# Rotary rows, norms, gates and weight loads moved between engines in a fused attention and expert layer

### What does this kernel compute?

```python
c_kv = x @ W_kv_down                                   # x: 32 x 256 x 128
k_rope = rotary(c_kv @ W_k_rope)                       # 32 columns
q_rope = rotary(x @ W_q_rope)
scores = q @ k.T per head (16 heads of 8) + q_rope @ k_rope.T
w = softmax(causal(scores / sqrt(40)))
x = layernorm(x + (w @ v) @ W_o)
top2 = two largest of softmax(x @ Wg), divided by their sum
moe = sum of top2 gates * (gelu(x @ Wu[e]) @ Wd[e])    # 8 experts, 128 -> 256 -> 128
x = layernorm(x + gelu(x @ W1) @ W2 + moe)
```

### What does the change do?

- The rotary rows: ScalarE rounds the sum straight into `rope_rows` (three copies a batch), VectorE subtracts into its low rows (two instructions a batch); the tile `roped` and its DMAs are gone.
- The norms: adding epsilon and the normalising itself go from VectorE to GpSimd; the last batch is stored in two halves.
- The gates: both come from a tanh of half the gap, in place of an exponential, a sum and a reciprocal; the expert numbers are compared as integers.
- The six loads of the wide weights are issued from ScalarE's queue, and x turned is loaded batch by batch. The bfloat16 identity is made on GpSimd.
- All lists of steps are arranged anew: VectorE takes 13 in place of 7 of the 36 `split_hidden` steps, and stands with them, `rotate` and `spread_rope` at other places.

```diff
...
             def split_rope(n, j):
-                engine.wait_ge(*made["add_rope", n, 0])
                 engine.wait_ge(*made["round_rope", n, 0])
-                if n >= 2:
-                    engine.wait_ge(st_rope[n - 2][LO], ROPE_STACKED[LO])
-                engine.tensor_tensor(roped[LO][:, n % 2, :], rope_sum[:, :], roped[HI][:, n % 2, :], ALU.subtract
+                rows = rope_rows[:, n % 2]
+                engine.tensor_tensor(rows[2 * DR:3 * DR, 0, :], rope_sum[0:DR, :], rows[0:DR, 0, :], ALU.subtract
                                      ).then_inc(semaphores["split_rope"], 1)
+                engine.tensor_tensor(rows[0:DR, 1, :], rope_sum[2 * DR:3 * DR, :], rows[2 * DR:3 * DR, 1, :],
+                                     ALU.subtract).then_inc(semaphores["split_rope"], 1)
...
+            def round_rope(n, j):
+                engine.wait_ge(*made["add_rope", n, 0])
+                spread_done(engine, n - 2)
+                rows = rope_rows[:, n % 2]
+                for to, of in [(rows[0:2 * DR, 0, :], rope_sum[0:2 * DR, :]),
+                               (rows[2 * DR:3 * DR, 1, :], rope_sum[2 * DR:3 * DR, :]),
+                               (rows[DR:2 * DR, 1, :], rope_sum[3 * DR:4 * DR, :])]:
+                    engine_copy(to, of).then_inc(done, 1)
...
-            def stack_rope(n, part):
-
-                wait(engine, dve_spread, SPREADS * (n - 1))
-                engine.wait_ge(*made["round_rope" if part == HI else "split_rope", n, 0])
-                for side in range(2):
-                    places = [g for g in range(3) if ROPE_PAIRS[g][side] == part]
-                    at, rows, first = places[0] * DR, len(places) * DR, side * 2 * DR
-                    engine.dma_start(rope_rows[at:at + rows, n % 2, side, :], roped[part][first:first + rows, n % 2]
-                                     ).then_inc(st_rope[n][part], 16)
...
-            sp.dma_start(xT_in[:, 1:NB], x_turned[1:NB].rearrange("b d t -> d b t")).then_inc(ld_x[1], 16)
+            sp.dma_start(xT_in[:, 1], x_turned[1]).then_inc(ld_x[1], 16)
...
+            for n in range(2, NB):
+                sp.dma_start(xT_in[:, n], x_turned[n]).then_inc(ld_x[n], 16)
...
+            def load_wide(n, j):
+                which, third = divmod(j, NX // THIRD)
+                e = slice(third * THIRD, (third + 1) * THIRD)
+                act.dma_start(wide_in[:, which, e], [w_up, w_down][which][:, e]).then_inc(ld_wide[j], 16)
...
-                act.activation(gap_exp[:, n, :], gap[:, n, :], ACT.Exp, scale=UNSCALE).then_inc(act_gap, 1)
+            def gap_tanh(n, j):
+                act.wait_ge(dve_route, n * N_ROUTE + 3 + 2 * NT)
+                act.activation(half_tanh[:, n, :, :], gap[:, n, :, :], ACT.Tanh, scale=UNSCALE / 2).then_inc(act_gap, 1)
...
+            def norm1(n, j):
+                pool.wait_ge(dve_ln1, (n + 1) * N_LN1)
+                pool.tensor_scalar(var_eps[0][:, n, :], mean_var[0][:, n, :, 1], EPS, None, ALU.add
+                                   ).then_inc(pool_rstd1, 1)
+                pool.wait_ge(pool_rstd1, 2 * n + 1)
                 pool.tensor_tensor(rstd[0][:, n, :], var_eps[0][:, n, :], minus_half[:, :], ALU.pow
                                    ).then_inc(pool_rstd1, 1)
+                pool.wait_ge(pool_rstd1, 2 * n + 2)
+                for t in range(NT):
+                    pool.tensor_scalar(tokens[:, n, t, :], tokens[:, n, t, :], mean_var[0][:, n, t, 0:1],
+                                       rstd[0][:, n, t:t + 1], ALU.subtract, ALU.mult).then_inc(pool_norm1, 1)
...
-            def norm1(n, j):
-                dve.wait_ge(pool_rstd1, n + 1)
-                for t in range(NT):
-                    dve.tensor_scalar(tokens[:, n, t, :], tokens[:, n, t, :], mean_var[0][:, n, t, 0:1],
-                                      rstd[0][:, n, t:t + 1], ALU.subtract, ALU.mult).then_inc(dve_ln1, 1)
...
             def spread_rope(n, half):
                 if half == 0:
                     stack_free(dve, n)
-                    for part in (HI, LO):
-                        dve.wait_ge(st_rope[n][part], ROPE_STACKED[part])
+                    dve.wait_ge(*made["round_rope", n, 0])
+                    dve.wait_ge(*made["split_rope", n, 0])
...
+            def gate_pair(n, j):
                 dve.wait_ge(act_gap, n + 1)
-                dve.tensor_scalar(gate_den[:, n, :], gap_exp[:, n, :], 1.0, W_SCALE, ALU.add, ALU.mult
+                dve.tensor_scalar(gate[:, n, :, :], half_tanh[:, n, :, :], 1.0, 0.5 / W_SCALE, ALU.add, ALU.mult
                                   ).then_inc(dve_gate, 1)
...
```

More of the change, by code:

```diff
@@ L81 @@
 KEEP_WARM = [4, 8]
-SHARED_STEPS = ["wide_lo", "split_x", "add_rope", "round_rope", "split_rope", "split_hidden"]
+SHARED_STEPS = ["wide_lo", "split_x", "add_rope", "split_rope", "split_hidden"]
+SPREAD_BY_DMA = []
+LAST_PARTS = [1] * (NB - 1) + [NT]
 PE_ORDER = """
[L86 to L122, removed]
@@ new lines @@
+    down_project:0:0@0 keep_warm:0:0 project_rope:0:0@6 project_qk:0:0@1 down_project:1:0@5 project_v:0:0@2
+    down_project:2:0@4 project_rope:1:0@3 project_v:1:0@0 project_qk:1:0@6 max_group:0:0@1 max_group:0:1@5
+    max_group:0:2@3 max_group:0:3@0 max_group:0:4@6 max_group:0:5@2 max_group:0:6@1 max_group:0:7@5
+    max_group:0:8@3 project_qk:2:0@4 max_group:0:9@0 max_group:0:10@4 project_v:2:0@6 keep_warm:0:1
+    max_group:0:11@2 max_group:1:0@1 transpose_max:0:0@5 max_group:1:1@3 max_group:1:2@5 max_group:1:3@0
@@ new lines @@
+    down_project:3:0@4 project_rope:2:0@2 max_group:1:4@1 project_qk:3:0@4 transpose_max:0:1@3 score_group:0:0@5
+    project_v:3:0@3 score_group:0:1@4 project_rope:3:0@2 max_group:1:5@0 max_group:1:6@5 max_group:1:7@1
+    max_group:1:8@4 max_group:1:9@2 values_step:0:0 max_group:1:10@0 max_group:1:11@5 score_group:0:2@1
+    score_group:0:3@4 score_group:0:4@2 score_group:0:5@1 score_group:0:6@4 score_group:0:7@0 values_step:0:1
+    score_group:0:8@2 values_step:0:2 transpose_max:1:0@5 score_group:0:9@1 values_step:0:3 score_group:0:10@4
@@ new lines @@
+    score_group:0:11@0 values_step:0:4 max_group:2:0@5 max_group:2:1@2 max_group:2:2@1 max_group:2:3@4
+    values_step:0:5 max_group:2:4@5 values_step:0:6 score_group:1:0@2 score_group:1:1@0 max_group:2:5@1
+    max_group:2:6@4 max_group:2:7@2 max_group:2:8@5 max_group:2:9@0 values_step:0:7 max_group:2:10@1
+    max_group:2:11@4 score_group:1:2@2 values_step:1:0 score_group:1:3@5 score_group:1:4@6 score_group:1:5@0
+    transpose_av:0:0@2 score_group:1:6@1 score_group:1:7@5 score_group:1:8@4 score_group:1:9@6 values_step:1:1
@@ new lines @@
+    transpose_max:2:0@0 values_step:1:2 values_step:1:3 score_group:1:10@1 score_group:1:11@5 values_step:1:4
+    max_group:3:0@0 max_group:3:1@4 max_group:3:2@6 max_group:3:3@1 max_group:3:4@5 values_step:1:5
+    values_step:1:6 values_step:1:7 score_group:2:0@0 score_group:2:1@4 max_group:3:5@6 max_group:3:6@1
+    max_group:3:7@3 max_group:3:8@5 max_group:3:9@0 max_group:3:10@6 max_group:3:11@1 score_group:2:2@4
+    score_group:2:3@3 values_step:2:0 score_group:2:4@5 score_group:2:5@4 score_group:2:6@0 score_group:2:7@3
@@ new lines @@
+    score_group:2:8@6 score_group:2:9@5 values_step:2:1 score_group:2:10@1 transpose_max:3:0@4 values_step:2:2
+    score_group:2:11@0 values_step:2:3 transpose_attn:0:0@3 values_step:2:4 transpose_av:1:0@4 values_step:2:5
+    project_out:0:0@2 score_group:3:0@6 score_group:3:1@5 values_step:2:6 transpose_attn:1:0@3 values_step:2:7
+    score_group:3:2@1 score_group:3:3@0 score_group:3:4@4 score_group:3:5@2 score_group:3:6@6 project_out:1:0@5
+    values_step:3:0 transpose_av:2:0@3 transpose_x1:0:0@1 score_group:3:7@5 score_group:3:8@0 score_group:3:9@4
@@ new lines @@
+    values_step:3:1 score_group:3:10@2 transpose_attn:2:0@3 score_group:3:11@6 router:0:0@1 up:0:0@5 up:0:1@0
+    transpose_x1:1:0@1 project_out:2:0@3 up:0:2@4 up:0:3@2 values_step:3:2 up:0:4@6 up:0:5@3 router:1:0@1
+    values_step:3:3 values_step:3:4 values_step:3:5 values_step:3:6 values_step:3:7 transpose_x1:2:0@5
+    down:0:0@1 down:0:1@0 down:0:2@4 up:0:6@2 up:0:7@1 down:0:3@5 router:2:0@0 transpose_av:3:0@6 up:0:8@4
+    down:0:4@3 up:1:0@5 transpose_attn:3:0@2 up:1:1@6 up:1:2@3 down:0:5@1 down:0:6@0 project_out:3:0@4 up:1:3@2
@@ new lines @@
+    up:1:4@1 up:1:5@5 up:1:6@0 down:0:7@4 up:1:7@6 down:0:8@3 up:1:8@2 down:1:0@4 up:2:0@1 down:1:1@5 down:1:2@3
+    up:2:1@0 up:2:2@4 down:1:3@6 up:2:3@5 transpose_x1:3:0@2 down:1:4@3 up:2:4@1 down:1:5@6 down:1:6@0
+    down:1:7@3 down:1:8@4 router:3:0@6 up:2:5@2 up:2:6@5 up:2:7@0 up:2:8@3 down:2:0@6 up:3:0@1 down:2:1@4
+    up:3:1@2 down:2:2@5 up:3:2@0 down:2:3@6 up:3:3@3 down:2:4@4 up:3:4@1 down:2:5@2 up:3:5@5 down:2:6@0
+    down:2:7@6 down:2:8@4 down:3:0@3 up:3:6@2 up:3:7@1 up:3:8@0 down:3:1@6 down:3:2@5 down:3:3@4 down:3:4@3
@@ new lines @@
+    load_wide:0:4 wide_hi:0:3 round_rope:2:0 exp_group:0:2 exp_group:0:3 exp_group:0:4 exp_group:0:5
```

(127 more changed lines are left out.)

229 lines of the change are left out of this document (67 added, 162 removed).

### What does the profiler show before the change?

One profiled execution on the slowest core, in us unless ns is written; L12 is line 12 of the kernel. 1 busy time (PEld: TensorE's weight loads), 2 busy tenths in 40 slices (PEclk: granted clock), 3 DMA queues, 4 the chain that ended last, 5 costly groups with the idle time before them and its releaser, 6 DMA issues.

```text
span 158.7 us, 3908 instructions; the slowest of 8 cores (153.0 to 158.7 us)
## 1 busy us (share of the span) xinstructions
PE 127.4 (80%) x1480; PEld 93.0 (59%) x1480; DVE 119.0 (75%) x315; ACT 90.0 (57%) x184; POOL 88.8 (56%) x122
## 2 busy tenths in 40 slices
PE   6859968068885999569999999999996999869910
PEld 4426754024352368253776686899975978769910
DVE  4565867099999199194796774899989989988882
ACT  3336241122875147711588899787894799825400
POOL 8144964004797097701278863288786718697901
PEclk9996899857999699955999999999999999999997
DMA  5842959603497015200000000000001000010101
GB/s 114 179 133 65 108 106 102 103 7 105 126 105 170 4 30 77 28 0 4 0 4 4 0 4 0 4 2 6 0 4 33 0 4 0 0 39 0 32 5 33
DMA packets 7566, 6.92 MB, mean 44 GB/s; under 512 B 668, under 2 KB 6652, under 8 KB 7548
## 3 DMA queue, kind: packets, MB, share of 16 engines
q1 hardware_dynamic: 7404, 6.61, 22.7%
q10 hardware_dynamic: 144, 0.07, 0.3%
HBM read 4.12 MB, written 0.52 MB: 29 GB/s over the span
## 4 chain that ended last, share of the span: by engine, by line
PE 30%; DVE 24%; DMA 14%; POOL 14%; issue 11%; SPq 2%; ACT 2%; POOLq 0%; DVEq 0%
PE banks L550 10%; DMA rope_rows<-roped_lo 9%; DVE tokens L1091 8%; PE avbank L659 6%; DMA xT_in<-x_turned 5%; POOL probs L873 4%; PE banks L640 4%; PE banks L616 3%; POOL wide_lo L408 3%; PE banks L613 3%; POOL hid_lo L442 2%; DVE tokens L1017 2%; DVE tokens L1112 2%; DVE stacks L941 2%; POOL roped_hi L429 2%
## 5 line engine op out<-in xcount | busy, mean ns | idle before, releaser
L442 POOL TENSOR_TENSOR hid_lo<-wide_in,hid_hi 128x512 f16<-128x512 f32 x29 | 33.3, 1173 | 13.4 <-ACT wide_in L834 13.4
L873 POOL TENSOR_SCALAR_AFFINE_SELECT probs<-probs 128x256 f32<-128x256 f32 (+1 forms) x48 | 25.2, 541 | 18.8 <-ACT probs L802 17.9
L949 DVE TENSOR_REDUCE neg_max<-banks 128x2 f32<-128x512 f32 (+1 forms) x48 | 30.4, 683 | 6.2 <-PE banks L616 6.1
L802 ACT ACTIVATE probs<-banks 128x512 f32<-128x512 f32 x48 | 25.8, 608 | 11.0 <-PE banks L640 10.9
L833 ACT ACTIVATE hid_hi<-banks 128x512 f16<-128x512 f32 x36 | 22.9, 637 | 9.2 <-PE banks L550 9.2
L613 PE MATMUL banks<-causal,ident_bf 128*128 128x256 bf16 (+1 forms) x48 | 16.8, 351 | 13.0 <-DVE neg_max L949 8.0
L550 PE MATMUL banks<-wide_hi,hid_hi 128*128 128x128 f16 x144 | 25.3, 220 | 2.4 <-DVE tokens L1091 2.4
L550 PE MATMUL banks<-wide_hi,hid_lo 128*128 128x128 f16 x144 | 25.2, 219 | 0.0
L550 PE MATMUL banks<-wide_lo,hid_hi 128*128 128x128 f16 x144 | 25.2, 219 | 0.0
L834 ACT ACTIVATE wide_in<-banks 128x512 f32<-128x512 f32 x36 | 23.3, 646 | 0.0
L1091 DVE SCALAR_TENSOR_TENSOR tokens<-banks,gates,tokens 128x128 f32<-128x128 f32 x64 | 19.4, 344 | 2.6 <-DVE tokens L1091 0.5
(11 more groups left out here) (134 smaller groups left out, 266.8 us busy)
## 6 DMA issues: line engine op xcount, KB each, us to landing
wide_in<-w_up SPq DMA_DIRECT2D x3, 384.0 KB, 8.4
wide_in<-w_down SPq DMA_DIRECT2D x3, 384.0 KB, 4.7
stacks<-qk SPq DMA_DIRECT2D x8, 128.0 KB
stacks<-qk SPq DMA_DIRECT2D x8, 64.0 KB
tokens<-x SPq DMA_DIRECT2D x1, 512.0 KB, 9.3
out<-tokens SPq DMA_DIRECT2D x4, 128.0 KB, 2.0
xT_in<-x_turned SPq DMA_DIRECT2D x1, 384.0 KB, 7.9
rope<-rope_tables SPq DMA_DIRECT2D x1, 256.0 KB, 5.8
```

What stands on the lines that cost most here:

```text
L442: engine.tensor_tensor(hid[LO][:, e, :], hid_full[:, e, :], hid[HI][:, e, :], ALU.subtract).then_inc(semaphores["split_hidden"], 1)
L802: act.activation(probs[:, g, :], bank_of["score_group", n, g], ACT.Exp, scale=SCORE_SCALE).then_inc(act_exp, 1)
L873: pool.affine_select(out=block_of, in_=block_of, compare_op=ALU.is_ge, fill=0.0, base=0, pattern=[[0, heads], [1, P]], channel_multiplier= ...
L949: dve.tensor_reduce(maxima(n)[:, t, piece, HI, first:first + nh], bank_of["max_group", n, g].rearrange("p (h k) -> p h k", h=nh), AX_X, AL ...
```

### What were the times without the change?

| what | value |
|---|---|
| time, median of 3 runs | 159.97 us (158.15 to 160.55) |
| time of the profiled execution | 160.56 us |
| its span on the slowest core (all cores) | 158.7 us (153.0 to 158.7) |
| TensorE matmuls, busy | 127.4 us, 80% |
| VectorE, busy | 119.0 us, 75% |
| ScalarE, busy | 90.0 us, 57% |
| GpSimd, busy | 88.8 us, 56% |
| chain that ended last, by engine | TensorE 30%, VectorE 24%, DMA 14%, GpSimd 14%, issue 11% |
| longest DMA lines in that chain | `rope_rows<-roped_lo` 9%, `xT_in<-x_turned` 5% |

### What happened to the run time?

Faster: a run takes 4.9% less time than it did.

The changed kernel takes 151.35 us (median of 4 runs, 150.70 to 151.69) against 160.26 us for the kernel before; the ratio is 0.951, with a 95% interval of 0.936 to 0.966. All times here are medians over every execution, while the ratios with their intervals compare only the fast executions of each kernel, so that a ratio differs somewhat from the quotient of two medians.

A forecast was written before the change was run, and what follows sets the result against it. VectorE's list was taken to set the pace until about 70 us, TensorE to be full from 86 to 120. 160.0 - 6 (DMA waits) - 1 (load of x) - 1.5 (tail) - 1 (middle) = 150.5 us, range 145.5 to 156.5.

The forecast's parts named there:

- net 9 us, of which I count 6: Up to about 70 us: removing the small DMAs saves 9 us net of added subtractions; 6 counted, as TensorE has other waits.
- the three waits that were added up: VectorE's idle 4.53 and 3.34 us for the DMA, and 3.58 us before a late rotary product: 11.5 us together.
- The subtractions cost 0.6 us a batch: VectorE's two new rotary-row subtractions: 0.6 us a batch, 2.4 in all, estimated from a 0.69 us product over four times their rows.
- The load of x, cut by batch, brings 1 us: At the front: the 7.86 us load of x, now cut by batch, should save 1 us.
- a lighter VectorE buys next to nothing: From 86 to 120 us: TensorE is busy 32.26 of 34.00 us, so less VectorE work gains almost nothing there.
- tail 1.5: Ahead of the last expert sums: the 2.29 us norm pair leaves VectorE, 2 us less; GpSimd's longer last norm returns 0.5.
- middle 1: In the middle: freed gates and norms, less six more splits on VectorE, save 1 us at most.
- The end, put at half a microsecond: At the tail: GpSimd's longer last norm gives back 0.5 us.
- GpSimd, with the norms in its list, holds up masks: Eight more GpSimd norm pairs delay masks and low parts; stacks' DMAs take over the front's wait: 161 us; slower over 2%: 0.06.
- the sum of 150.5 us: Whole kernel: 160.0 less 6 and 1 at the front, 1.5 at the tail and 1 in the middle.
- the front term: Up to about 70 us: 6 us saved by removing the small DMAs that VectorE waits for.

### Why was the prediction right, and which of its steps were not?

The main cause is the removal of the small DMAs that carried the rotary rows into the compact tile. With that part alone put into the old kernel, it took 151.68 us beside 159.08 (ratio 0.954), as much as the whole change gains (0.951); with the DMAs alone put back into the changed kernel, it took 157.81 us and stood level with the old one beside it (158.82, ratio 1.000). The second run overstates the part: the new lists (the fixed orders of steps on each engine) put the first copies of the rows ahead of all maxima, so there the two waits for the DMAs were 15.2 us long, and 7.9 us in the old lists.

In what follows the middle core is the median of the eight, and the expert stage runs from the first gelu to the last expert sum.

- **"VectorE stands idle for these DMAs; net 9 us, of which I count 6."** Right in the mechanism, and somewhat undersized: the part alone is worth 7.4 us. Of the three waits that were added up, only the two for the DMA went (4.53 and 3.34 us); the 3.58 us ahead of a late rotary product stayed, at 3.81, in the old lists, and is gone in the changed kernel, whose lists place that product elsewhere. What made up for it is the slowest core, which sets the time: the middle core won 5.4 us up to its last expert sum, the slowest span 7.9 (158.7 to 150.8). From 67 to 86 us, after VectorE's last wait for the DMA, TensorE's granted clock was 0.82 to 1.00 of full speed on the eight cores before, lowest on the slowest core: there TensorE had stood idle 2.90 us for the spread rows, and from 69 to 73 us its clock was at the lower level (1.2 GHz, 0.50). With the rows written directly it was 1.00 on all eight cores. That the idle time caused the lower clock was not tried by itself.
- **"The subtractions cost 0.6 us a batch, from a product over four times their rows."** Mis-sized by a factor of two. In the changed kernel the two of all four batches take 4.9 us, against 2.4 forecast. A subtraction over 32 partitions took 0.42 us at best, and one of the same row length over 128 partitions, in the kernel with the DMAs put back, 0.41: fewer rows did not make it shorter.
- **"The load of x, cut by batch, brings 1 us."** Not seen. Its piece in the chain is 6.01 us instead of 7.86, but with the load uncut and the rows written directly it took 5.8 us on the slowest core; and the middle core's first maximum came at 22.1 us instead of 20.9. The spread rows of the first batch stand ready at 15.9 us in the changed kernel, yet its first score product starts only at 22.28. Ahead of it TensorE stands idle for 5.1 to 9.1 us on the eight cores (1.6 to 2.7 before), and from 18 to 26 us, in that idle time and behind it, its granted clock on the slowest core is at the lower level (1.2 GHz, 0.50); over 16.00 to 31.44 us it is 0.67 to 0.78 on the eight cores, where it was 0.85 to 0.94 before. That product also waits for the transfers of the heads' own rows, and these are issued behind a 512 KB load of the tokens that the changed kernel starts at 4.50 us; but on seven of the cores the profile names no releaser, and this was not tried.
- **"TensorE is busy 32.26 of 34.00 us, so a lighter VectorE buys next to nothing; tail 1.5, middle 1."** This step failed. The changed kernel takes 52.4 us for the expert stage instead of 58.2, on every core but one (52.0). The stretch that was read, 86 to 120 us, was indeed full, and is so after the change (32.17); but over the whole stage TensorE was idle 6.9 of 58.2 us on the slowest core, and is idle 2.8 of 52.4 now. What the forecast missed is that TensorE waits for VectorE's expert sums: 5.2 us in this stage with the norms put back on VectorE in the new lists, 0.8 us with them on GpSimd (2.4 us in the kernel before). It takes the moved norms and the new lists together: norms back on VectorE in the new lists make the stage 58.5 us; norms, gates and rotary rows changed in the old lists make it 56.5. The new lists were not parted from the new load queues and the split store.
- **Why that gain does not show in the sum.** The rest of the change gives it back. Beside the kernel with the rotary rows alone, the whole change reaches the first gelu 3.5 us later (89.6 against 86.1; 88.4 with the norms back on VectorE) and needs 1.6 us more behind the last expert sum (6.1 against 4.5), for an expert stage 5.5 us shorter. The end, put at half a microsecond, was undersized by a factor of three.
- **"GpSimd, with the norms in its list, holds up masks"** was the strongest way to no gain, and a cost of this kind exists: with the norms alone moved, the first two norms each stood 2.7 us in front of masks, the first gelu came 2.7 us later and the kernel was 1.0% slower. But what TensorE is seen to wait for there is the norms themselves (2.1 to 2.3 us on every core, 0.3 before), not masks. It was too small to undo 7.4 us.

So the sum of 150.5 us came out near 151.35 because the front term was nearly right, and by luck: the other terms, two of them far off, cancel against a loss ahead of the expert stage that was not in the sum.

### What carries over to other kernels?

A small transfer in front of an engine that works strictly in order can cost far more than its bytes suggest: here one of 16 KB took 9.69 us to land and kept VectorE idle for 4.53, and letting ScalarE and VectorE write the rows directly gained 7.4 us. Price each wait by what ends it: a wait for TensorE's product did not go away with the DMAs beside it (3.58 us, then 3.81). A stage in which the busiest engine looks full over one stretch can still hold waits elsewhere, so read it from end to end. Move work to an idle engine and its list together, and test parts alone and taken out of the whole: here the same move of the norms cost about 1.6 us in the old lists and was worth about 4 in the new ones.

### What did the runs show that was not expected?

The duration of VectorE's steps goes with what GpSimd does beside it. In the changed kernel the product of picks and gates took this (VectorE's timeline):

```profile
99.46 1.11 DVE L1083 TENSOR_TENSOR pick<-pick,gate 128x32 f32<-128x32 f32 x1
...
111.36 0.19 DVE L1083 TENSOR_TENSOR pick<-pick,gate 128x32 f32<-128x32 f32 x1
```

GpSimd was in a run of four 128x512 subtractions in the first case (97.12 to 101.63 us) and in a norm in the second. In the old kernel the same normalising of two tiles on VectorE took 0.60 us at the very end and 2.29 us while GpSimd subtracted. The Trainium skill, GPSIMD Engine Reference, section "Key points", says that GpSimd shares its SBUF interfaces with VectorE and contends with instructions that have two SBUF inputs or use a two-port mode; the trace agrees, by a factor of six for the small product.

The small DMAs landed between 1.8 and 10.4 us after their issue (median 2.6) on the old kernel's slowest core, for 16 or 32 KB; the one in the chain, 9.69 us, fell in a stretch with the DMA engines 0.79 busy.
